# Other slots for the norm, in_proj, convolution and out_proj beside the scans of a state-space layer

### What is the reference?

```python
def _mamba_layer(xf, ...):              # xf: group-normed input, [B, L, 512]
    mu = jnp.mean(xf, -1, keepdims=True)
    var = jnp.mean(jnp.square(xf - mu), -1, keepdims=True)
    xn = (xf - mu) * jax.lax.rsqrt(var + EPS) * ln_w + ln_b
    xz = xn @ in_proj_w.T                               # 512 -> 2048
    xin, z = jnp.split(xz, 2, axis=-1)                  # 1024 channels each
    xs = silu(causal_conv4(xin) + conv_b)               # depthwise, 4 taps
    x_dbl = xs @ x_proj_w.T                             # 1024 -> 32 + 16 + 16
    dt, Bm, Cm = x_dbl[..., :32], x_dbl[..., 32:48], x_dbl[..., 48:]
    delta = jax.nn.softplus(dt @ dt_proj_w.T + dt_proj_b)
    # scan over the tokens, for 1024 channels x 16 states:
    #   h = exp(delta * A) * h + (delta * xs) * Bm ;  y = sum_n h * Cm
    y = selective_scan(xs, delta, A, Bm, Cm) + xs * D_skip
    return (y * silu(z)) @ out_proj_w.T                 # 1024 -> 512

x = x + _mamba_layer(group_norm(x), ...)
x = x + linear_attention(group_norm(x), ...)
```

### What was edited?

It changes constants alone; no instruction is added or dropped. A constant is the slot, out of the 128 of a chunk, in which the named instruction is issued on its engine. The group norm of the next chunk's x (NORM), its mean (MEAN) and the centering (CENTER) move two slots later; the squares and the variance up to two slots later; the in_proj products (IN_MM) of the first three channel tiles by 6, 5 and 2 slots earlier, those of the tiles 3 to 7 to other slots (65 to 59, 70 to 68, 75 to 74, 81 and 87 as they were). The steps that follow a tile's last product are 3, 5, 6 and 8 slots behind it (4, 7, 7 and 9 before). The out_proj products and adds move by 0 to 3 slots earlier, and a few products stand up to 4 slots later.

```diff
 X_LOAD = STEPS - 6
-NORM, MEAN, CENTER = (4, 5, 7, 8), (6, 7, 8, 9), 11
-SQUARE, VARIANCE = (12, 14), (13, 14, 15, 17)
-RSTD, NEWTON, SCALE, AFFINE = 20, 23, 24, 26
-
-IN_MM = ((37, 38, 39, 40), (49, 50, 51, 52), (57, 58, 59, 60), (65, 66, 67, 68), (70, 71, 72, 73), (75, 76, 77, 78),
+NORM, MEAN, CENTER = (6, 7, 8, 9), (8, 9, 10, 11), 13
+SQUARE, VARIANCE = (14, 15), (15, 16, 17, 19)
+RSTD, NEWTON, SCALE, AFFINE = 21, 23, 24, 26
+
+IN_MM = ((31, 32, 33, 34), (44, 45, 46, 47), (55, 56, 57, 58), (59, 60, 61, 62), (68, 69, 70, 71), (74, 75, 76, 77),
          (81, 82, 83, 84), (87, 88, 89, 90))
-TAP3, CONV, TANH, SILU = 4, 7, 7, 9
+TAP3, CONV, TANH, SILU = 3, 5, 6, 8
...
-OUT_MM = ((None, None, None, None, None, None, None, 13), (17, 17, 18, 18, 20, 20, 21, 23),
-          (29, 30, 31, 31, 32, 34, 35, 37), (43, 44, 45, 46, 48, 49, 51, 52))
-OUT_ADD = (17, 27, 41, 56)
+OUT_MM = ((None, None, None, None, None, None, None, 12), (16, 18, 18, 20, 21, 22, 23, 24),
+          (27, 28, 29, 30, 35, 36, 37, 38), (41, 42, 43, 48, 49, 50, 51, 51))
+OUT_ADD = (15, 26, 40, 53)
```

### What does the profiler show before the change?

How to read it: one execution, slowest core, us unless ns; L and a number is a source line. 1 busy time by engine, 2 the same in 40 slices (tenths; PEclk the granted TensorE clock), 3 DMA queues, 4 the chain that set the end, 5 groups by cost and what they waited for, 6 DMA issues and landing times. The chain is left out here.

```text
span 2192.8 us, 33019 instructions; the slowest of 8 cores (2165.6 to 2192.8 us)
## 1 busy us (share of the span) xinstructions
PE 1972.4 (90%) x10966; PEld 1419.3 (65%) x10966; DVE 1835.3 (84%) x1975; ACT 1575.3 (72%) x2961; POOL 1778.1 (81%) x1058
## 2 busy tenths in 40 slices
PE   1788998999899989999899989999999999879999
PEld 1356675666566656667666756666666666658787
DVE  4689997999889989999889988998999888932464
ACT  1588887788688878788778877888788777633462
POOL 1079898889888998889888989899889999944472
PEclk9889999999999999999999999999999999989999
DMA  9040025100610061005310331015100710050001
GB/s 281 25 107 1 1 54 141 34 16 9 166 54 15 2 172 41 30 1 112 102 30 1 82 112 47 3 28 167 34 16 6 228 34 15 10 207 1 1 1 39
DMA packets 88871, 132.99 MB, mean 61 GB/s; under 512 B 24092, under 2 KB 46236, under 8 KB 88316
## 3 DMA queue, kind: packets, MB, share of 16 engines
q1 hardware_dynamic: 85532, 124.58, 20.2%
q10 hardware_dynamic: 3168, 6.29, 1.0%
HBM read 118.46 MB, written 12.39 MB: 60 GB/s over the span
## 5 line engine op out<-in xcount | busy, mean ns | idle before, releaser
L872 POOL TENSOR_TENSOR hs<-hs,c_rows 128x1024 f32<-128x1024 f32 x512 | 1118.9, 2192 | 11.3 <-DVE hs L830 10.5
L830 DVE TENSOR_TENSOR_SCAN hs<-bank,carry,hs 128x512 f32<-128x512 f32 x576 | 712.4, 1265 | 50.1 <-POOL hs L863 33.6
L1084 PEld LDWEIGHTS bank<-identity,hs 128*128 128x128 f32 x4096 | 482.3, 142 | 243.0 <-issue 202.5
L863 POOL TENSOR_TENSOR hs<-du,b_rows 128x512 f32<-128x512 f32 x384 | 493.2, 1284 | 161.0 <-issue 77.4
L830 DVE TENSOR_TENSOR_SCAN hs<-da,carry,bank 128x512 f32<-128x512 f32 x448 | 565.4, 1272 | 58.7 <-ACT da L564 30.6
L1084 PE MATMUL bank<-identity,hs 128*128 128x128 f32 x4096 | 555.2, 274 | 19.9 <-POOL hs L872 19.7
L564 ACT ACTIVATE bank<-delta,neg_a 128x512 f32<-128x512 f32 x576 | 390.4, 683 | 190.9 <-DVE hs L830 134.1
L918 PE MATMUL bank<-b_diag,du_t 128*128 128x128 f32 x2560 | 346.9, 279 | 30.9 <-DVE hs L830 27.8
L564 ACT ACTIVATE da<-delta,neg_a 128x512 f32<-128x512 f32 x448 | 319.7, 714 | 58.0 <-DVE hs L830 56.0
L918 PEld LDWEIGHTS bank<-b_diag,du_t 128*128 128x128 f32 x2560 | 314.6, 194 | 43.1 <-DVE hs L830 30.4
L953 PE MATMUL bank<-xn,w_in_x 128*128 128x512 f32 x512 | 260.7, 601 | 26.0 <-DVE xs L745 17.4
(11 more groups left out here) (217 smaller groups left out, 2367.7 us busy)
## 6 DMA issues: line engine op xcount, KB each, us to landing
c_rows<-b_and_c_rows SPq DMA_DIRECT2D x64, 512.0 KB, 12.2
b_rows<-b_and_c_rows SPq DMA_DIRECT2D x72, 256.0 KB, 12.1
w_out<-in_out_proj SPq DMA_DIRECT2D x30, 512.0 KB, 4.1
b_diag<-b_diagonals SPq DMA_DIRECT2D x35, 256.0 KB, 7.2
x<-x SPq DMA_DIRECT2D x8, 1024.0 KB, 12.2
xres<-in_x SPq DMA_DIRECT2D x28, 256.0 KB, 7.5
x<-xres SPq DMA_DIRECT2D x28, 256.0 KB, 2.4
xn<-in_x ACTq DMA_DIRECT2D x6, 1024.0 KB, 19.6
```

The costliest lines, as they stand in the source:

```text
L830: dve.tensor_tensor_scan(state(step), decay, inflow, carry[:, STATE * j + n:STATE * j + n + 1], ALU.mult, ALU.add).then_inc(h_ready, 1)
L863: pool.tensor_tensor(state(at), du[:, to % 2, :], b_rows[:, row, :], ALU.mult).then_inc(dbu_pool, 1)
L872: pool.tensor_tensor(hs[:, two, 0:T], hs[:, two, 1:], c_rows[:, n - 1:n + 1, :], ALU.mult).then_inc(hc_ready, 2)
L1084: mm = pe.matmul(y_ps[:, q * P:(q + 1) * P], weighted(STATE * (JT * c + js) + ns)[:, q * P:(q + 1) * P], identity[:, :], start=ns == 0 and ...
```

### How long did it take before?

| what | before |
|---|---|
| time, median of 3 runs | 2193.15 us (2186.5 to 2208.87) |
| profiled execution | 2194.57 us, span of its slowest core 2192.8 us |
| spans of the eight cores | 2165.6 to 2192.8 us |
| PE busy | 1972.4 us, 90% of the span |
| DVE busy | 1835.3 us, 84% |
| POOL busy | 1778.1 us, 81% |
| ACT busy | 1575.3 us, 72% |
| POOL product with C (L872) | 512 of them, mean 2192 ns |
| DVE scans (L830) | 1024 of them, means 1265 and 1272 ns |
| DVE convolution taps (L739) | 135.0 us in 180 recorded, mean 750 ns |

### What did the forecast say?

No one engine was taken to bound a whole chunk, VectorE its middle. 18 us from the x tile wait and 9 us from evener convolutions and removed waits sum to 27: 2193 - 27 = 2166 us, between 2142 and 2188.

### Did it help?

Change in run time: +4.7%.

The changed kernel takes 2314.97 us (median of 4 runs, 2301.70 to 2339.89), the kernel before 2198.63 us beside it: a ratio of 1.0471, 95% interval 1.0409 to 1.0532. The profiled execution took 2303.97 us, its cores 2276.7 to 2302.2 us. In some executions one die shows a lower TensorE clock and takes longer, so ratios here are of the executions without that (2301.70 and 2303.97 us of the change), while medians are of all. By the ratio the change costs 104 us. What follows compares chunks 2 to 6 on the least disturbed core of each profile; those two cores differ by 111.1 us over the whole span (2276.7 against 2165.6).

The account below looks back on a forecast made before the run.

Parts of the forecast that it names:

- two gains: Over the kernel: 18 us from a shorter x tile wait, 9 us from evener convolutions and removed waits, 27 us together.
- the wait for the x tile shrinks by two slots: At ScalarE's first norm, slot 4: the 7.1 us wait shrinks 3.6 us, all on the path, counted five times, 18 us.
- VectorE is full in the middle: Mid-chunk VectorE, busy 28.9 of 29 us, is the bound; spreading convolutions shares in 1.3 us a chunk, 9 us over seven.
- the tanh no longer stands in its convolution's own slot: On ScalarE, behind a tile: a wait of 3.5 us a chunk goes, within the 1.3 us a chunk counted.
- in_proj starts after the silu: On TensorE: products start once the silu frees their bank, ending 2.2 us of waiting, within the 1.3 us a chunk counted.
- The way to no gain: Second and third eighths: crowded TensorE, late sums, GpSimd waiting; 3 us or more lost in each of seven chunks, about 2195 us.

### Why was the prediction wrong?

The forecast was 2166 us, 27 us less than 2193; measured were 2315 us against 2199 in the medians and a ratio of 1.0471, 104 us more. No work was added. **The main cause: VectorE does the steps of a chunk in a fixed order and is busy 93% of it (1056.2 of 1132.9 us in five chunks), and the change put its convolutions, silus, adds and norm steps so close behind the instructions of ScalarE and TensorE that make their inputs that it arrives first and waits, with all its scans behind it.** Its idle time in the five middle chunks rose from 76.8 to 149.4 us, 72.6 of the 78.0 us by which they grew. Over the whole span the least disturbed cores differ by 111.1 us, and of the 33.1 us outside these five chunks 29.6 lie in chunks 0 and 1.

The step of the prediction that failed is its sum: two gains, and no term for what the moved instructions of VectorE would wait for their inputs. In a chunk these waits came to 4.5 us before the convolutions, 2.1 before the silus, 1.6 before the out_proj adds, and 5.7 us more than before around the norm. That is 13.9 us a chunk, where the prediction counted gains of 3.6 and 1.3 us.

The direct test: with the convolution, tanh and silu one slot later, and every product where the change had put it, the least disturbed core took 2235.0 us instead of 2276.7, and the kernel's ratio to the kernel before was 1.0300 instead of 1.0471. The tanh on ScalarE moved with them, so this test is of the distances and not of VectorE's instructions alone. The three parts of the change each cost by themselves: the norm 1.2% (interval 0.2 to 2.1), the steps behind a tile 2.4% (1.6 to 3.1), the products with the adds 3.0% (1.8 to 4.3). They add to more than 4.7%, because one wait can hide another: with the steps alone put back to their old distances, the five chunks took 1210.7 us against 1211.0, since the out_proj add lost the convolution that had stood ahead of it and waited 3.08 instead of 0.84 us.

What stays open: TensorE is as busy as VectorE (1061.3 of 1132.9 us before, 1084.6 of 1211.0 after), and the cause of its 23.3 us more was not looked for. And part of VectorE's added idle time, 2.1 us a chunk, is of scans that wait for an exponential of ScalarE, which itself had waited.

Point by point:

- **That the wait for the x tile shrinks by two slots, 3.6 us, all of it on the path, 18 us gained.** This step failed, twice. The wait was real, but it belonged to some cores: it came to 26.8 us in sum on the slowest core before and to 0.5 us on another, whose chunks took 226.6 us. The mean of the eight cores was 14.7 us, and with the norm alone two slots later it was 9.6 us: about 5 us shorter, not 18. And the move had a price that wasn't looked for. The centering, 2.3 us of VectorE, moved into slot 13, where the silu of z stands too. It waits 1.7 us there for the mean. An inflow in slot 11, behind the centering before, waits 2.6 us now. By the program it needs a state buffer that TensorE's sum frees; in one chunk (core 0) that sum starts at 608.13 us, behind the products for the mean, and the inflow at 608.83, but the profile names no releaser. The step behind the reciprocal root (L716) waits 1.8 us in slot 23 instead of 0.6, since its exponential was put a slot later while its reader stayed. Alone, the norm in its new slots took 2228.9 us against 2204.2, a ratio of 1.0116. Chunk 0, whose x tile comes with the setup and has no such wait, took 227.4 against 221.2 us there (medians of the eight cores, from its first scan to that of the next chunk), at a clock of 0.944 against 0.958, so part of this may be the clock.
- **That VectorE is full in the middle, and fewer convolutions there relieve it, part of 9 us gained.** Failed. VectorE did become less full there, 28.3 of 31 us in a middle stretch where it had been busy 28.9 of 29. A place with idle time was read as a place where work fits in for nothing; but the work comes with its inputs' dates. The convolution stood two slots behind the tap-3 product (ScalarE's product with the last tap) instead of three. In slot 76 ScalarE had four scalings (1.26 us together) and its own copies to do first, in the lines below, and VectorE stood 1.68 us.
- **That the tanh no longer stands in its convolution's own slot, and in_proj starts after the silu.** Both waits did go. They were idle time of ScalarE and TensorE, 3.5 and 2.2 us a chunk; what VectorE lost by them was not measured. Taking them away by moving VectorE's instructions forward turned them into waits of VectorE. The tanh of the first tile even came a slot ahead of the out_proj product that reads its buffer (slot 40 against 41). ScalarE waited 5.2 us there, and the silu behind it 1.5 us. The profile names no releaser, but with the tanh in slot 41 the wait is 1.2 us and ends with that product.
- **The way to no gain: TensorE crowded by the moved products, late sums, GpSimd waiting for free buffers, 3 us or more a chunk.** Right that the cost could outweigh the gain, but not by this path. With the products and adds alone in their new slots GpSimd waited 3.9 us in five chunks for a buffer freed by a sum, as before. Its wait did grow with the whole change, from 3.9 to 12.4 us, and with the norm alone, to 9.9 us. The moved products cost VectorE 6.4 us of waits for such buffers in five chunks, when alone, and more through the adds placed right behind them, 27.6 us.

A chunk of the changed kernel, core 0, VectorE at slots 75 and 76 (start, duration, idle before):

```profile
981.84 1.27 DVE L830 TENSOR_TENSOR_SCAN hs<-bank,carry,hs 128x512 f32<-128x512 f32 x1
984.79 2.34 DVE L739 SCALAR_TENSOR_TENSOR bank<-raw,w_conv,bank 128x512 f32<-128x512 f32 x3 [1.68 <-ACT bank L643]
987.04 1.28 DVE L830 TENSOR_TENSOR_SCAN hs<-bank,carry,hs 128x512 f32<-128x512 f32 x1
```

and ScalarE ahead of it, which had itself waited for a scan of VectorE:

```profile
981.30 0.69 ACT L564 ACTIVATE bank<-delta,neg_a 128x512 f32<-128x512 f32 x1 [2.08 <-DVE hs L830]
981.93 1.26 ACT L578 ACTIVATE du_scaled<-du_t,b_turned 128x128 f32<-128x128 f32 x4
983.11 0.57 ACT L637 ACTIVATE raw<-bank 128x512 f32<-128x512 f32 x1
...
984.01 0.75 ACT L643 ACTIVATE bank<-bank,b_conv,w_conv 128x512 f32<-128x512 f32 x1
```

That wait of ScalarE for a scan is why, busy only 913 of 1133 us before the change, it can't run ahead to hide anything: its exponentials are two slots ahead of the scans and write over a ring of buffers that the scans free. So a wait of VectorE also holds ScalarE, and the next input is late by it. The scan of slot 76 had its own inputs, but it stands behind the convolution. The Trainium skill, PSUM — Partial Sum Buffer, section Engine vs sequencer instructions, calls the queues of ScalarE, VectorE and GpSimd strict FIFOs; the rows agree, the scan starts at 987.04 us, as the convolution, from 984.79 for 2.34 us, ends.

### What carries over to other kernels?

Where several engines are busy over 90% and run in fixed order, price a move of slots by the distance from each producer to its consumer, counted in what the producer's engine has queued in those slots, and not by how evenly busy shares spread. A wait of an engine with time to spare can be the slack that keeps the bounding engine from waiting; ask which engine will wait instead. And before a wait of the slowest core is put in the sum, look for it on the fastest core of the same run.

### What did the runs show that was not expected?

The same kernel's waits for the x tile differ strongly between the cores of one execution, in the kernel before from 0.5 to 26.8 us in sum. The chunks of the core with 0.5 us took 226.6 us, those of the core with 26.8 us up to 232.5 us. From the issue of such a load to its landing it took 11.4 us on the first and 19.6 us on the second (medians of six); why is open.

A lower clock goes with single chunks that are much longer. With the products and adds alone in their new slots, the second chunk took 256 us on core 4, at a mean granted clock of 0.87, and 236 us on core 0 at 1.00, in the same execution. TensorE was busy 239.8 of the 256 us, against 213.6 of 236. The windows, core 4 first, then core 0:

```profile
347.00:603.00 256.00, 239.81 (x1227) 168.57 (x1226) 213.42 (x215) 182.70 (x348) 206.23 (x121) 0.87 0.20 51
...
338.00:574.00 236.00, 213.60 (x1230) 150.17 (x1231) 212.30 (x216) 183.06 (x348) 206.82 (x122) 1.00 0.20 59
```

Chunk 0 of the changed kernel, from its first scan to that of chunk 1, took 234.1 us on core 0 at a granted clock of 0.94 and 246.2 us on core 4 at 0.84, against 221 to 222 us before at 0.96. So about 12 of the 25 us by which it grew on core 4 go with the clock. Why the clock fell more in one run than in another stays open. The account of chunks 2 to 6 above is on cores at 0.98 to 1.00.
